# Packed loads, biases folded into weights, and first queries and keys in two pairs, in an eight-core transformer kernel

### What is the reference?

```python
x = x + tanh(g_xattn[0]) * L0_xattn(layernorm(x), ctx, mask, Wq, bq, Wk, bk, Wv, bv, Wo, bo)
x = x + tanh(g_ffn[0])   * L0_ffn(layernorm(x), ...)        # 8 experts and a shared one, top 2
x = x + tanh(g_xattn[1]) * L1_xattn(ctx, ctx, layernorm(x), mask2, Wk, bk, Wv, bv, Wq, bq, Woff, boff, Wo, bo)
x = x + tanh(g_ffn[1])   * L1_ffn(layernorm(x), W, b, logits, u)

def L1_xattn(k, v, q, ...):
    K, V, Qp = k @ Wk.T + bk, v @ Wv.T + bv, q @ Wq.T + bq
    off = Qp @ Woff.T + boff                      # 5 sampled positions for each of 16 heads
    loc_x = mod(ref + off + loc, sign_lens)
    ...                                           # two neighbours of each position, weighed
    return ctx @ Wo.T + bo

def L1_ffn(x, W, b, logits, u):
    idx = argmax(log_softmax(logits) - log(-log(u)))
    return x @ W[idx] + b[idx]
```

### What was edited?

Seventeen loads become part of five: the keys' input and weights, the masks, one row with all bias rows and small vectors, the constants, and the matrices. The bias row is spread over 128 partitions by two products with a row of ones (piece Rw). The first block's queries and all keys are handled in two pairs of head groups (K.0 and K.1), queries first. In G0 the transposed X goes into the query product without normalization: Wq1 is centred (its row means taken off) once, and rstd is multiplied in when the product is read. Biases are added on VectorE or GpSimd. In G3 the last layer's product takes the unnormalized row, with a centred W, and rstd enters at the last addition. The sum of the key mask (L) becomes a product on TensorE.

```diff
-    A0s.0 P.0 A0a.0 K.0 A0b.0 Sh.0 W0.0 A1.0.0-1 Sh.1 A1.0.2-3 Sh.2 A1.0.4-5 A2.0 ...
+    A0s.0 P.0 A0a.0 A0b.0 Rw.0 K.0-1 Sh.0 W0.0 A1.0.0-1 Sh.1 A1.0.2-3 Sh.2 A1.0.4-5 A2.0 ...
...
             sp.dma_start(cst[:], consts).then_inc(ld_cst, 16)
-            sp.dma_start(bqkc[:].rearrange("p w g -> p (w g)"), bqk).then_inc(ld_b, 16)
-            for dst, src in ((ctxP[:, 1:1 + S2], ctxT), (Wk4[:].rearrange("p g c -> p (g c)"), wk4)):
-                sp.dma_start(dst, src).then_inc(ld_k, 16)
-            for dst, src in ((mraw[:], mask.rearrange("(t p) k -> p t k", p=128)), (mrawM[:], maskT[0:KM]),
-                             (mrawR[:], maskT[KM:S2])):
-                sp.dma_start(dst, src).then_inc(ld_mask, 16)
-            for dst, src in ((sml[:], smalls.partition_broadcast(128)), (km[:], kmask.partition_broadcast(128))):
-                sp.dma_start(dst, src).then_inc(ld_small, 16)
-            for dst, src in ((Wv[:], wv), (bv_rows[:], bv.partition_broadcast(128)), (brow[:], rows)):
-                sp.dma_start(dst, src).then_inc(ld_v, 16)
+            sp.dma_start(keys_in[:], keys).then_inc(ld_k, 16)
+            sp.dma_start(masks_in[:], masks).then_inc(ld_mask, 16)
+            sp.dma_start(rowin[:], rows).then_inc(ld_rows, 16)
             for i in range(NE // 3):
                 sp.dma_start(w1f[i][:], w1[3 * i:3 * i + 3].rearrange("e d i -> d e i")).then_inc(ld_w1[i], 16)
             sp.dma_start(M[:], mats).then_inc(ld_mats, 16)
-            sp.dma_start(boffr[:], boff).then_inc(ld_mats, 16)
-            for dst, src in ((Wr2[:], wr2b), (br1[:], br1_col), (b1c[:], b1_cols), (B2[:], b2)):
-                sp.dma_start(dst, src).then_inc(ld_moe, 16)
...
+                elif kind == "Rw":                                     # ScalarE
+                    act.wait_ge(misc_ready, m + 1)
+                    act.activation(rowall[:, 0:434], MISC[:, 0:434], ACT.Identity).then_inc(misc_free, 1)
...
+                    act.activation(rowall[:, 434:868], DOWN[:, 0].rearrange("p i d -> p (i d)")[:, 0:434], ACT.Identity).then_inc(rows_ready, 1)
...
+                elif kind == "Rw":                                     # TensorE
+                    pe.wait_ge(ld_rows, 16)
...
+                    for half in range(2):
+                        part = slice(half * 434, (half + 1) * 434)
+                        last = pe.matmul(DOWN[:, 0].rearrange("p i d -> p (i d)")[:, 0:434] if half else MISC[:, 0:434], ones_row[:],
+                                         rowin[:, part], start=True, stop=True)
...
+                    pe.wait_ge(k_ready, pair + 1 if b == 0 else 2)     # A1, TensorE
+                    pe.wait_ge(q_ready, pair + 1 if b == 0 else b + 2)
...
-                elif kind in ("A0a", "F0a", "G0a", "G3c"):
+                elif kind == "G0a":
+                    pe.wait_ge(x2_ready, b + 1)
+                    transposed(m, X[:, b])
+                elif kind in ("A0a", "F0a"):
                     pe.wait_ge(xn_ready, norm_at[piece] + 1)
                     transposed(m, xn[:, b])
...
                 elif kind == "G3b":
-                    rows_out(m, t1[:], WoT, b_out1)
+                    pe.wait_ge(x2_ready, b + 1)
+                    pe.wait_ge(ot_ready, NB)
+                    pe.wait_ge(wog_ready, 1)
+                    pe.matmul(SUM[:, b * T:(b + 1) * T], X[:, b], ident, start=True, stop=False)
+                    take_misc(m)
+                    pe.matmul(MISC[:, 0:D], t1[:], WoTg[:], start=True, stop=True).then_inc(misc_ready, 1)
+                    pe.matmul(SUM[:, b * T:(b + 1) * T], WoTg[:], t1[:], start=False, stop=True).then_inc(xt_ready, 1)
                 elif kind == "G3d":
-                    pe.wait_ge(wsel_ready, 1)
-                    pe.wait_ge(chosenT_ready, 1)
-                    pe.wait_ge(ld_w8, 16 * 2)
+                    pe.wait_ge(wfin_ready, 1)
+                    pe.wait_ge(xtv_ready, b + 1)
                     take_misc(m)
-                    pe.matmul(MISC[:, 0:D], chosenT[:], b8[:], start=True, stop=False)
-                    pe.matmul(MISC[:, 0:D], t1[:], Wsel, start=False, stop=True).then_inc(misc_ready, 1)
+                    pe.matmul(MISC[:, 0:D], t2[:], Wfin[:, 0], start=True, stop=True).then_inc(misc_ready, 1)
...
+                    step(dve.tensor_scalar(rstds[:, b], rstd[:, b], sgn[:], None, ALU.mult))   # G0c, VectorE
                     dve.wait_ge(misc_ready, m + 1)
-                    dve.tensor_scalar(p[0], MISC[:, 0:HN], cst[:, C_LOC + b:C_LOC + b + 1], sgn[:], ALU.add, ALU.mult)
-                    step(dve.tensor_scalar(p[1], MISC[:, 0:HN], cst[:, C_LOC + b:C_LOC + b + 1], per, ALU.add, ALU.mult))
+                    step(dve.scalar_tensor_tensor(out=p[0], in0=MISC[:, 0:HN], scalar=rstds[:, b], in1=offb[:, b],
+                                                  op0=ALU.mult, op1=ALU.add))
...
                 elif kind == "G3d":                                    # VectorE
-                    add_misc(m, b, 3)
+                    dve.wait_ge(xc_ready, b + 1)
+                    dve.wait_ge(rstd_ready, stat_at["G3s", b] + 1)
+                    dve.wait_ge(misc_ready, m + 1)
+                    dve.scalar_tensor_tensor(out=X[:, b], in0=MISC[:, 0:D], scalar=rstd[:, b], in1=Xb[:, b],
+                                             op0=ALU.mult, op1=ALU.add).then_inc(misc_free, 1)
```

More of the change, by code:

```diff
@@ L55 @@
[L55 to L59, removed]
@@ L72, in order, with build @@
     return pieces
-def build(nc, x, ctxT, mask, maskT, kmask, consts, smalls, wq4, wk4, bqk, wv, bv, rows, mats, wr2b, br1_col, b1_cols,
-          w1, w2, b2, boff, w8, b8_src, out):
+def build(nc, x, keys, masks, consts, wq4, rows, mats, w1, w2, w8, b8_src, out):
     ctx = ExitStack()
@@ L344, in _ @@
             pool.nop().then_inc(pre_pool, 1)
-            for t, v in ((ctxP[:, 0:1], 0.0), (ctxP[:, 1 + S2:], 0.0), (VH[:], 0.0), (VT[:], 0.0)):
+            for t, v in ((VH[:], 0.0), (VT[:], 0.0)):
                 step(pool.memset(t, v))
@@ L350, in _ @@
                 kind, b = piece[0], piece[1]
+                if kind == "G3s":
+                    pool.wait_ge(x3_ready, b + 1)
+                    pool.wait_ge(wfin_ready, 1)
+                    pool.tensor_tensor(Xb[:, b], X[:, b], Wfin[:, 1], ALU.add).then_inc(xc_ready, 1)
                 if stat_at.get(piece):
                     inverse_root(stat_at[piece], b)
-                elif kind == "K":
-                    pool.wait_ge(ld_k, 16 * 2)
+                    if kind == "G0s":
+                        pool.wait_ge(x2_ready, b + 1)
+                        pool.wait_ge(xg_ready, 1)
+                        pool.tensor_tensor(Xb[:, b], X[:, b], b_out1, ALU.add).then_inc(xb_ready, 1)
+                elif kind == "B":
+                    pool.wait_ge(rows_ready, 2)
+                    pool.wait_ge(gate_ready, 1)
+                    step(pool.tensor_scalar(b_out, b_out, tg[:, 0:1], None, ALU.mult))
+                    step(pool.tensor_scalar(b_out1, b_out1, tg[:, 1:2], None, ALU.mult))
+                    pool.wait_ge(xn_ready, NB)
+                    pool.tensor_tensor(X[:], X[:], b_out.unsqueeze(1).broadcast_to((128, NB, D)), ALU.add).then_inc(xg_ready, 1)
+                elif kind == "G0b":
+                    pool.wait_ge(qr_ready, b + 1)
+                    pool.tensor_tensor(Qx[:, b], Qx[:, b], b_q1.rearrange("p (h d) -> p h d", d=DK).unsqueeze(2)
+                                       .broadcast_to((128, H, 2, DK)), ALU.add).then_inc(qx_ready, 1)
+                elif kind == "K" and b == 0:
+                    pool.wait_ge(ld_k, 16)
                     for two in range(2):
@@ L370, in _ @@
                         step(pool.memset(t[:], v))
[L371 to L375, removed]
                     step(pool.memset(TAB[:, 1].rearrange("p a h c -> p (a h c)"), 0.0))
@@ L420, in _ @@
                 elif kind == "K":
+                    pair = (2 * b, 2 * b + 1)
                     act.wait_ge(bqkl_ready, 1)
-                    act.wait_ge(k4_ready, 1)
-                    for g in range(NG):
+                    act.wait_ge(q4_ready, 1)
+                    for g in pair:
+                        last = act.activation(nhq[:, g], query_rows(b if kind == "A0b" else 0, g), ACT.Identity, scale=cst[:, C_SQ:C_SQ + 1],
+                                              bias=bqkl[:, 0, g:g + 1])
+                    last.then_inc(nhq_ready, 1)
+                    act.wait_ge(k4_ready, b + 1)
+                    for g in pair:
                         last = act.activation(nhk[:, g], key_rows(g), ACT.Identity, scale=cst[:, C_SK:C_SK + 1],
@@ L602, in _ @@
                     last.then_inc(k4_ready, 1)
+                elif kind == "Rw":
+                    pe.wait_ge(ld_rows, 16)
+                    pe.wait_ge(ones_ready, 1)
+                    take_misc(m)
[3 more added lines that the diff above has]
+                                         rowin[:, part], start=True, stop=True)
```

(79 more changed lines are left out.)

293 lines of the change are left out of this document (166 added, 127 removed).

### What does the profiler show before the change?

How to read it: one execution, slowest core, us unless ns; L and a number is a source line. 1 busy time by engine, 2 the same in 40 slices (tenths; PEclk the granted TensorE clock), 3 DMA queues, 4 the chain that set the end, 5 groups by cost and what they waited for, 6 DMA issues and landing times.

```text
span 144.1 us, 3294 instructions; the slowest of 8 cores (137.0 to 144.1 us)
## 1 busy us (share of the span) xinstructions
PE 112.5 (78%) x1267; PEld 80.6 (56%) x1267; DVE 89.6 (62%) x285; ACT 57.2 (40%) x150; POOL 27.4 (19%) x44
## 2 busy tenths in 40 slices
PE   6695810998879969999998899769577758979343
PEld 2261400786537869899985679629173245854221
DVE  4429943959862543377677226478998289989530
ACT  3061089671207686558653654012226003140000
POOL 7580010970011311131100000020009200010010
PEclk9999995599999999999999999999999986999965
DMA  5716999990000000000000079940019992000000
GB/s 135 138 39 146 324 334 250 283 265 6 5 0 0 7 0 0 5 0 5 0 2 0 11 187 193 337 197 5 0 22 205 203 391 111 2 5 18 0 0 18
DMA packets 11816, 13.86 MB, mean 96 GB/s; under 512 B 1927, under 2 KB 8728, under 8 KB 11801
## 3 DMA queue, kind: packets, MB, share of 16 engines
q1 hardware_dynamic: 11385, 13.26, 33.3%
q10 hardware_dynamic: 416, 0.39, 0.9%
HBM read 13.44 MB, written 0.21 MB: 95 GB/s over the span
## 4 chain that ended last, share of the span: by engine, by line
issue 27%; PE 23%; DVE 18%; DMA 15%; ACT 6%; SPq 5%; POOL 3%; POOLq 0%; DVEq 0%; ACTq 0%
DMA w1f<-in_w 8%; PE DOWN L759 6%; DMA OHR<-scratch_positions 6%; PE UP L749 4%; ACT W L439 3%; DVE OHM L1080 2%; POOL rstd L340 2%; PE MISC L550 2%; POOL gt L391 1%; ACT nhq L433 1%; DMA scratch_positions<-jT 1%; DVE cx L1116 1%; DVE GV L1113 1%; SPq L283 1%; PE SUM L641 1%
## 5 line engine op out<-in xcount | busy, mean ns | idle before, releaser
L562 PE MATMUL UP<-idle_rows 128*128 128x512 bf16 x92 | 25.8, 411 | 3.7 <-DVE idle_rows L863 1.2
L485 ACT ACTIVATE hT<-UP,b1c 128x128 f32<-128x128 f32 x72 | 20.2, 373 | 8.7 <-PE UP L749 8.3
L340 POOL TENSOR_TENSOR rstd<-ve,mhalf 128x1 f32<-128x1 f32 x8 | 4.9, 609 | 79.1 <-DVE ve L821 79.1
L759 PE MATMUL DOWN<-W,hT 128*128 128x128 f32 x144 | 18.9, 280 | 0.0
L759 PEld LDWEIGHTS DOWN<-W,hT 128*128 128x128 f32 x144 | 17.1, 192 | 0.4 <-issue 0.2
L562 PEld LDWEIGHTS UP<-idle_rows 128*128 128x128 bf16 x92 | 8.8, 104 | 14.4 <-issue 2.2
L503 ACT ACTIVATE GV<-RING 128x256 f32<-128x256 f32 x10 | 6.3, 631 | 23.1 <-PE RING L789 23.1
L749 PE MATMUL UP<-xnTf,W 128*128 128x128 f16 x216 | 14.5, 219 | 0.0
L749 PEld LDWEIGHTS UP<-xnTf,W 128*128 128x128 f16 x216 | 13.1, 98 | 0.6 <-issue 0.2
L786 PEld LDWEIGHTS RING<-TAB,OHM 128*128 128x128 f16 x320 | 9.3, 97 | 6.8 <-issue 4.1
L786 PE MATMUL RING<-TAB,OHM 128*128 128x32 f16 x320 | 9.6, 177 | 4.2 <-issue 2.6
(11 more groups left out here) (227 smaller groups left out, 205.8 us busy)
## 6 DMA issues: line engine op xcount, KB each, us to landing
OHM<-scratch_positions SPq DMA_DIRECT2D x10, 512.0 KB, 9.1
w1f<-in_w SPq DMA_DIRECT2D x3, 768.0 KB, 13.8
W<-in_w SPq DMA_DIRECT2D x3, 768.0 KB, 11.1
OHR<-scratch_positions SPq DMA_DIRECT2D x8, 160.0 KB, 6.8
W<-in_w SPq DMA_DIRECT2D x1, 512.0 KB
M<-in_mats SPq DMA_DIRECT2D x1, 440.5 KB
Wq<-in_wq ACTq DMA_DIRECT2D x1, 256.0 KB, 4.6
Wk<-in_wk SPq DMA_DIRECT2D x1, 256.0 KB, 4.8
```

The lines of the kernel that those rows point to most:

```text
L340: pool.tensor_tensor(rstd[:, b], ve[:, b], mhalf[:], ALU.pow).then_inc(rstd_ready, 1)
L485: last = act.activation(hT[:, i % HSLOTS, chunk], UP[:, i % 2, chunk], ACT.Silu, scale=1.0 / W1SCALE, bias=b1c[:, piece[2] * NC + c:piece[ ...
L562: pe.matmul(UP[:, bank], idle_rows[:, 0:128], idle_rows[:], start=True, stop=True)
L759: last = pe.matmul(o, hT[:, i % HSLOTS, c * T:(c + 1) * T], W2[:, e, c, :], start=(c == 0), stop=(c == NC - 1))
```

### How fast was the old version?

| what | before |
|---|---|
| median of 3 runs | 145.7 us (144.46 to 146.29) |
| the profiled execution's own time | 145.84 us |
| its span, slowest of 8 cores | 144.1 us (cores 137.0 to 144.1) |
| busy PE / DVE / ACT / POOL | 112.5 / 89.6 / 57.2 / 27.4 us |
| DMA | 13.86 MB in 11816 packets, mean 96 GB/s |
| TensorE granted clock, 20 to 30 us | 0.66 |
| TensorE granted clock, 130 to 144 us | 0.80 |

### What happened to the run time?

The kernel now needs 4.2% more time.

The changed kernel took 151.67 us (median of 4 runs, 150.90 to 152.59), beside 145.34 us for the kernel before (median of 4 runs): a ratio of 1.0417, with a 95% interval of 1.0306 to 1.0529. It is slower by about 4%.

The account below looks back on a forecast made before the run. The prediction took the path to be bound at the start (load of W1), the second block's positions and the last layer: 5.0 + 1.5 + 3.3 = 9.8 us, discounted to 8.7, giving 137.0 us, between 133.5 and 140.8.

Parts of the forecast that it names:

- 0.5 us, copies included: At the start: the cost of the bias product and its copies, some 0.5 us taken off the 5.5 us gain.
- the second block's positions: Second block, from the end of X to the first position step, 4.68 us: counted as path, 1.5 us gain in all.
- The gain at the start, 5.5 us: At the start: packed small loads let W1 land earlier, ending ScalarE's 7.28 us idle time; 5.5 us gained.
- The maxima: At the start: row maxima, begun from the first pair of head groups, would end near 18 us, from 19.09.
- the shorter wrapping of the positions: Second block's positions: fewer wrapping steps, 0.6 us gained.
- The step from X to the positions: Second block: normalization leaves the path from X to the first position step; 0.9 us gained, given VectorE's queued work.
- The end: Last layer: the product runs beside the statistics, saving 2.86 us, and near 0.4 us for the bias product; 3.3 us.
- strongest case against a gain: W1 still lands near 18.5 us, TensorE waits for the bias row, VectorE table work grows: 143.5 us; slower 0.02.

### Why was the prediction wrong?

The prediction was 137.0 us, faster by 6%; the measured kernel was slower by 4%, 151.67 us against 145.34.

**Main cause.** Every engine walks one list of pieces in order, and the change made an engine wait in three pieces of it, with the path to the end behind each wait: one piece is new, one was moved and given more work, one kept its place and now waits for another engine. With nothing altered but the places of these three (one of them split in two) the kernel went from a ratio of 1.0417 (1.0306 to 1.0529) to 0.9832 (0.9780 to 0.9883), and by the medians of all executions from 151.67 us beside 145.34 to 146.16 beside 146.70. So the places make the loss of 4%; that the kernel is then faster than the one before is not sure. The step of the prediction that failed is that it added up gains and left these waits out: it gave the first 0.5 us and the other two nothing. The three:

- *The product that spreads the bias row stands ahead of the keys.* The prediction gave it 0.5 us, copies included. It held TensorE for 3.2 us (10.55 to 13.74 on the slowest core) and put the first scores at a median of 17.37 us, from 14.39. Moved alone behind the first scores, it let these come at 13.34, and the ratio was 1.0247 (1.0169 to 1.0324). Half of the 3.2 us was the clock: TensorE had idled twice in front (1.85 us for the normalized rows, 1.32 us for Wq), and from 10 to 20 us its granted clock was 0.60 in the mean and 0.50, or 1.2 GHz, while the two products ran; with eight idle products more ahead of the queries it stayed at 1.00, or 2.4 GHz, and the pair took 1.65 us, the first scores came at 15.34, and the ratio was 1.0191 (1.0080 to 1.0302). The Trainium skill's page "TensorE: Matmul & The Clock Gate", section "What's actually happening", says that half rate is the default and that activity releases it; both runs agree with that.
- *Y, which centres the query weights, stands between two expert products.* It had stood far ahead of the experts before. The prediction left it out of the sum. Its product waits for VectorE, which gets to the centring only behind the router, so the next expert product came 2.33 us after the transpose ahead of it instead of 0.13, and the stretch from the first block's expert weights to the second's went from 14.38 to 17.61 us. With Y alone moved behind the fourth of these expert products, the 0.13 came back and the stretch was 15.44 us.
- *L, the sum of the key mask, became a TensorE product, and stands late in the list.* The prediction counted nothing. VectorE idled 2.63 us for it, and the positions of block 1, from which the second attention gathers, came 5.94 us after X, the residual rows, from 4.53. With L alone moved ahead to where VectorE idles, they came after 4.15 us, and X of block 2 came 23.3 us after X of block 1 and not 25.8. The prediction took the second block's positions for the path; but those of the first block gate it, since X of block 2 follows the first block's selection matrix by a median of 2.55 us in every run.

The Trainium skill's page "PSUM — Partial Sum Buffer", section "Engine vs sequencer instructions", says that the queues of ScalarE and VectorE are strictly first in, first out, and that matmuls start in program order. The three waits agree with it.

The clock fell elsewhere too: the granted clock over the whole span, in the mean of the eight cores, was 0.94 before, 0.90 in the changed kernel and 0.93 with the three pieces moved. How much of the 4% goes through it was not separated.

**The gain at the start, 5.5 us.** The step was to read ScalarE's wait for the expert weights W1 from the slowest core: 7.28 us of idle time there, with NMT, the transposed row maxima that wait behind the casts of W1, at 24.85. That row was true and not typical. On core 1 and core 5, in the timeline of the kernel before (ScalarE, one line of each):

```profile
12.48 1.48 ACT L439 ACTIVATE W<-w1f 128x1536 f16<-128x1536 f32 x1 [1.03 <-DMA w1f<-in_w]
```

```profile
15.23 1.48 ACT L439 ACTIVATE W<-w1f 128x1536 f16<-128x1536 f32 x1 [2.22 <-DMA w1f<-in_w]
```

The seven other cores waited 1.03 to 3.73 us, and the median distance from the maxima to NMT was 1.39 us; in the changed kernel, where nothing waits for W1, it is 0.50, so about 0.9 us was to be had. Core 5 ended its span at 143.7 us, 0.4 us before the core with the long wait, and so would have set the time. The packing itself did what was hoped: no core waited for W1 any more, and with the bias row moved behind the first scores the cast begins at 11.25 to 13.70 us without a wait, against 12.48 to 18.58 before. But it also had Wq land later (5.5 to 7.6 us after its issue, from 3.1 to 4.6), for which TensorE then waited.

**The maxima.** The prediction had them near 18 us, since they begin from the first pair of head groups. They came at a median of 23.91 us, from 19.52. Beside the late first scores, VectorE does the second pair's queries and keys before it reduces the first scores, and the stretch from first scores to maxima grew from 4.99 to 6.85 us. With the bias row alone moved away the first scores come 1.0 us sooner than before, and the maxima, at 20.05, still 0.5 us later. So this step failed by itself: the earlier start was more than taken back. That the order on VectorE is the reason is read from the timeline; no run changed it.

**What held.** In the second block the shorter wrapping of the positions was to gain 0.6 us and gained 0.53: from the first position step to the last wrapped position VectorE takes 3.45 us before and 2.92 after, on all cores. The step from X to the positions was to gain 0.9 us and measured 0.89 (5.03 to 4.14); that it hit so well is chance, for in six further kernels that have the same code there and differ in order or in idle products the step took 4.27 to 4.93 us. The end was to gain 3.3 us and measured 3.17 (8.53 to 5.36, and 5.36 to 5.48 in every kernel that has the new last layer). Ahead of it 1.24 us was lost between the two blocks' attention sums (14.04 to 15.28): new products for the last layer now stand between the gathers on TensorE, and VectorE waits 1.16 us for the gather behind them. That is read from the timelines and was not tested.

**The case against itself.** The prediction's strongest case against a gain named the wait for the bias row ahead of the keys, and work added on VectorE, priced the whole at 143.5 us and gave a slowdown a chance of 0.02. So the right wait was in view, at too small a price, and it stood beside a late W1, which did not come. The waits in Y and in L were not in it: work that goes to an engine with time to spare also goes to a place in a list.

### What carries over to other kernels?

When a change adds a piece to a hand-made order, follow for each new piece what its first instruction waits for and what stands behind it on the same engine; busy time and operation counts do not show this, and here three such waits made the difference between a 4% loss and a time level with the kernel before or a little under it. Take a wait from all cores before it is counted as a gain: the slowest core's row may be its own accident. A small product in front of everything else should be priced at the clock that the engine has at that moment.

### What did the runs show that was not expected?

Two cores of the changed kernel, 2 and 3, show a granted clock of 1.00 throughout the first 20 us, yet their bias-row products took 1.81 and 1.65 us, as on cores whose record says 0.50, and not 0.99 and 0.89 as at 1.00 elsewhere. The duration of a known product is the safer clock reading. The Trainium skill's page "TensorE: Matmul & The Clock Gate", section "Seeing it yourself", warns that the recorded events of the gate have been unreliable; this agrees.

Eight more idle products at the start cost little where they stand: the first queries began at a median of 8.06 us, 7.87 without them, and the first scores came 2.0 us sooner.

The stretch between the two attention sums has two lengths. Before, it took 14.03 or 14.04 us on five cores and 16.41 to 16.52 on three; in the changed kernel 15.28 on five and 17.43 to 17.80 on three. On one core of each kind in each kernel the granted clock of its first 14 us was 1.00 with the short length and 0.76 in the mean with the long one. Which cores get the long one differs between the profiled executions, and what decides it stays open.
